# One wait dropped in the opening layernorm, and a closing gating stage moved to GpSimd with more buffers, in an eight-core attention and feed-forward kernel

### What does this kernel compute?

```python
# x: (8, 2048, 1024) f32, one (2048, 1024) slice per core
xn = _layernorm(x, axis=-1)
s = _L0_attn_ref(xn, ...)        # latent attention, 16 heads, causal
g = _silu(_L0_ffn_ref(xn, ...))  # 2 layers: local attention (window 512), gated FFN
x = x + s * g
return x

def _layernorm(x, axis=-1, eps=1e-5):
    m = jnp.mean(x, axis=axis, keepdims=True)
    v = jnp.var(x, axis=axis, keepdims=True)
    return (x - m) / jnp.sqrt(v + eps)
```

### What was edited?

In the opening stage the second copy out of PSUM no longer waits for the first one, but for the transpose alone. The first attention projection waits for the copies of the tiles that it reads in place of the whole stage; the barrier before it stays. In the closing stage the silu scratch becomes two buffers, the product `silu(y) * s` is computed by GpSimd in place of VectorE, and the buffers for the loads of `x` and for the output grow from 2 to 4 tiles. The additions stay on VectorE.

```diff
@@ opening stage
             t_e1 = p.v(lambda e, c=c, tt=tt, pt=pt: e.tensor_copy(
                 out=ych(c, tt * 128, 128), in_=pt), waits=[t_tr])
             t_e2 = p.v(lambda e, c=c, tt=tt, pt=pt: e.tensor_copy(
-                out=xbch(c, tt * 128, 128), in_=pt), waits=[t_e1])
+                out=xbch(c, tt * 128, 128), in_=pt), waits=[t_tr])
             pr_done([b], t_e1)
             pr_done([b], t_e2)
+            xn_tile_tok[tt].append(t_e2)
@@ first projection
-                8, [tok_wkv] + tok_p0,
+                8, [tok_wkv] + sum((xn_tile_tok[4 * sp + i] for i in range(4)), []),
@@ closing stage
-    sg_scr = ar.alloc("sg_scr", [128, T], F32)
+    sg_scr = ar.alloc("sg_scr", [128, 2 * T], F32)
     s_ld = ar.alloc("s_ld", [128, 2 * T], F32)
-    x_ld = ar.alloc("x_ld", [128, 2 * D], F32)
-    o_st = ar.alloc("o_st", [128, 2 * D], F32)
+    x_ld = ar.alloc("x_ld", [128, 4 * D], F32)
+    o_st = ar.alloc("o_st", [128, 4 * D], F32)
...
-        t_si = p.s(lambda e, c=c: e.activation(out=sg_scr[:, :], in_=ych(c), func=AF.Silu,
-                                               bias=0.0, scale=1.0),
-                   waits=y_ready + [prev_silu] + tok_sg[-1:])
-        prev_silu = t_si
-        t_m = p.v(lambda e, c=c, par=par: e.tensor_tensor(
-            out=ych(c), in0=sg_scr[:, :], in1=s_ld[:, par * T:(par + 1) * T], op=ALU.mult),
+        t_si = p.s(lambda e, c=c, par=par: e.activation(
+            out=sg_scr[:, par * T:(par + 1) * T], in_=ych(c), func=AF.Silu,
+            bias=0.0, scale=1.0),
+            waits=y_ready + [sg_rd[par]])
+        t_m = p.g(lambda e, c=c, par=par: e.tensor_tensor(
+            out=ych(c), in0=sg_scr[:, par * T:(par + 1) * T],
+            in1=s_ld[:, par * T:(par + 1) * T], op=ALU.mult),
             waits=[t_si, t_s])
         s_rd[par] = t_m
+        sg_rd[par] = t_m
...
     for tt in range(NTT):
-        par = tt % 2
+        par = tt % 4
         t_x = p.ydma(lambda e, tt=tt, par=par: e.dma_start(
             out=x_ld[:, par * D:(par + 1) * D], in_=x_in[tt * 128:(tt + 1) * 128, :]),
-            waits=[x_rd[par]], chain=f"xs{par}")
+            waits=[x_rd[par]], chain=f"xs{par % 2}")
...
-            ev = p.v(lambda e, c=c, par=par, pt=pt: e.tensor_tensor(
+            eng = p.v if c % 2 == 0 else p.v
+            ev = eng(lambda e, c=c, par=par, pt=pt: e.tensor_tensor(
                 out=o_st[:, par * D + c * 128: par * D + c * 128 + 128], in0=pt,
```

More of the change, by code:

```diff
@@ L348, in build_program @@
     last_tile_tr = [None, None]
+    xn_tile_tok = {}
     _lvl = globals().get("_DEV_P0_LEVEL", 4)
@@ L354, in build_program @@
         xs = xstage[:, b0:b0 + D]
+        xn_tile_tok.setdefault(tt, [])
         tok_xl = p.ydma(lambda e, tt=tt, b0=b0: e.dma_start(
@@ L1740, in build_program @@
     p.barrier()
-    sg_scr = ar.alloc("sg_scr", [128, T], F32)
+    sg_scr = ar.alloc("sg_scr", [128, 2 * T], F32)
     s_ld = ar.alloc("s_ld", [128, 2 * T], F32)
-    x_ld = ar.alloc("x_ld", [128, 2 * D], F32)
-    o_st = ar.alloc("o_st", [128, 2 * D], F32)
+    x_ld = ar.alloc("x_ld", [128, 4 * D], F32)
+    o_st = ar.alloc("o_st", [128, 4 * D], F32)
     s_rd = [None, None]
+    sg_rd = [None, None]
     tok_sg = []
-    prev_silu = None
     for c in range(NCH):
@@ L1754, in build_program @@
             waits=[s_rd[par]] + tok_s_done, chain=f"sr{par}")
-        t_si = p.s(lambda e, c=c: e.activation(out=sg_scr[:, :], in_=ych(c), func=AF.Silu,
-                                               bias=0.0, scale=1.0),
-                   waits=y_ready + [prev_silu] + tok_sg[-1:])
-        prev_silu = t_si
-        t_m = p.v(lambda e, c=c, par=par: e.tensor_tensor(
-            out=ych(c), in0=sg_scr[:, :], in1=s_ld[:, par * T:(par + 1) * T], op=ALU.mult),
+        t_si = p.s(lambda e, c=c, par=par: e.activation(
[5 more added lines that the diff above has]
+            in1=s_ld[:, par * T:(par + 1) * T], op=ALU.mult),
             waits=[t_si, t_s])
         s_rd[par] = t_m
+        sg_rd[par] = t_m
         tok_sg.append(t_m)
-    x_rd = [None, None]
-    o_wr = [None, None]
+    x_rd = [None] * 4
+    o_wr = [None] * 4
     out_toks = []
     for tt in range(NTT):
-        par = tt % 2
+        par = tt % 4
         t_x = p.ydma(lambda e, tt=tt, par=par: e.dma_start(
             out=x_ld[:, par * D:(par + 1) * D], in_=x_in[tt * 128:(tt + 1) * 128, :]),
-            waits=[x_rd[par]], chain=f"xs{par}")
+            waits=[x_rd[par]], chain=f"xs{par % 2}")
         x_rd[par] = t_x
```

### What did one profiled run look like?

How to read it: one execution, slowest core, us unless ns; L and a number is a source line. 1 busy time by engine, 2 the same in 40 slices (tenths; PEclk the granted TensorE clock), 3 DMA queues, 4 the chain that set the end, 5 groups by cost and what they waited for, 6 DMA issues and landing times.

```text
span 3935.6 us, 41526 instructions; the slowest of 8 cores (3896.9 to 3935.6 us)
## 1 busy us (share of the span) xinstructions
PE 2806.2 (71%) x12144; PEld 1201.4 (31%) x12144; DVE 1278.9 (32%) x2614; ACT 1425.8 (36%) x2337; POOL 165.4 (4%) x182
## 2 busy tenths in 40 slices
PE   2376767777778667787487788786777839869853
PEld 1122122222223224442033333333444114324321
DVE  5546760000001564443600100274444531101122
ACT  1110436666673356661033032046674113103110
POOL 0000000000000320000000000040000000000000
PEclk9986697777778865558688888895555959888875
DMA  2310330000002200000163153200000044144234
GB/s 61 67 20 1 91 76 16 25 16 25 17 17 79 61 1 1 1 2 11 23 93 56 28 88 56 54 1 1 1 1 12 0 72 70 30 72 65 35 107 149
DMA packets 100671, 157.57 MB, mean 40 GB/s; under 512 B 14906, under 2 KB 67772, under 8 KB 99434
## 3 DMA queue, kind: packets, MB, share of 16 engines
q0 software_dynamic: 69952, 82.83, 13.5%
q1 hardware_dynamic: 30508, 72.08, 5.7%
HBM read 208.35 MB, written 29.36 MB: 60 GB/s over the span
## 4 chain that ended last, share of the span: by engine, by line
PE 55%; DVE 14%; DMA 11%; ACT 10%; issue 9%; SPq 1%; POOL 1%; DVEq 0%; ACTq 0%; POOLq 0%
PE P L1692 8%; PE P L1634 8%; PE P L1626 8%; PE P L502 4%; PE P L918 4%; PE P L870 4%; DMA w1g<-w 3%; PE P L1390 3%; ACT pn L1336 2%; PE P L1317 2%; PE P L959 2%; DMA x_ld<-x 2%; PE P L1176 2%; DMA w2b<-w 2%; PE P L1494 2%
## 5 line engine op out<-in xcount | busy, mean ns | idle before, releaser
L1626 PE MATMUL P<-hln,w1a 128*128 128x512 bf16 (+1 forms) x1408 | 352.1, 395 | 177.5 <-DMA w1a<-w 177.5
L884 ACT ACTIVATE ptb<-P,misc 128x1024 bf16<-128x1024 f32 (+7 forms) x384 | 322.1, 863 | 137.7 <-PE P L870 81.7
L1634 PE MATMUL P<-hln,w1g 128*128 128x512 bf16 (+1 forms) x1408 | 347.2, 391 | 10.7 <-DMA w1g<-w 10.7
L1645 ACT ACTIVATE asc<-P,lt_g 128x512 bf16<-128x512 f32 (+1 forms) x176 | 120.9, 687 | 580.2 <-PE P L1626 579.0
L1659 DVE TENSOR_TENSOR mid<-asc,glu 128x512 bf16<-128x512 bf16 (+1 forms) x176 | 74.8, 425 | 701.3 <-ACT glu L1652 701.3
L1390 PE MATMUL P<-ptf,v_tok 128*64 128x128 bf16 x1120 | 165.8, 307 | 140.0 <-ACT ptf L228 92.8
L918 PE MATMUL P<-ptb,v 128*65 128x512 bf16 (+3 forms) x640 | 232.1, 435 | 34.7 <-DVE attnT L971 34.2
L1626 PEld LDWEIGHTS P<-hln,w1a 128*128 128x128 bf16 (+1 forms) x1408 | 141.9, 101 | 361.5 <-issue 224.1
L870 PE MATMUL P<-qh,kh 96*128 96x512 bf16 (+3 forms) x640 | 216.1, 408 | 39.8 <-ACT ptb L884 28.5
L971 DVE TENSOR_TENSOR attnT<-P,bcn_sb 64x1024 bf16<-64x1024 f32 x32 | 39.0, 1217 | 612.1 <-ACT bcn_sb L965 612.1
L1344 ACT ACTIVATE pz<-pn,misc 128x640 bf16<-128x640 bf16 (+4 forms) x256 | 194.8, 761 | 98.7 <-DVE misc L1341 70.3
(11 more groups left out here) (203 smaller groups left out, 3588.5 us busy)
## 6 DMA issues: line engine op xcount, KB each, us to landing
w1a<-w POOLq DMA_DIRECT2D x20, 1024.0 KB, 9.7
w1g<-w POOLq DMA_DIRECT2D x20, 1024.0 KB, 13.9
w2a<-w POOLq DMA_DIRECT2D x4, 2816.0 KB, 21.1
w2b<-w POOLq DMA_DIRECT2D x4, 2560.0 KB, 15.7
xstage<-x SPq DMA_DIRECT2D x16, 512.0 KB, 3.4
s_scratch<-s_stage SPq DMA_DIRECT2D x32, 256.0 KB, 2.4
s_ld<-s_scratch SPq DMA_DIRECT2D x8, 1024.0 KB, 5.0
x_ld<-x SPq DMA_DIRECT2D x16, 512.0 KB, 4.0
```

The lines of the kernel that those rows point to most:

```text
L884: ex = p.s(lambda e, pt=pt, off=off, lspan=lspan, pb=pb: e.activation(out=pt_sb[pb][:, 0:lspan], in_=pt[:, off:off + lspan], func=AF.Exp, ...
L1626: sla=sla, hlo=hlo, w1a=w1a: e.matmul(sla[0][0:wdt, sla[1]:sla[1] + 512], w1a[jj][:, k * gw + mi * 128: k * gw + mi * 128 + wdt], hln[:, k ...
L1634: slg=slg, hlo=hlo, w1g=w1g: e.matmul(slg[0][0:wdt, slg[1]:slg[1] + 512], w1g[jj][:, k * gw + mi * 128: k * gw + mi * 128 + wdt], hln[:, k ...
```

### What were the times without the change?

| what | us |
|---|---|
| time, median of 2 runs | 3931.47 (3929.86 to 3933.07) |
| the profiled execution, its own time | 3937.14 |
| its span, slowest core | 3935.6 |
| spans of the 8 cores | 3896.9 to 3935.6 |
| TensorE busy in the span | 2806.2 (71%) |
| VectorE busy | 1278.9 (32%) |
| ScalarE busy | 1425.8 (36%) |
| GpSimd busy | 165.4 (4%) |
| opening stage, 0:162 us: VectorE's copies of L419 and L421 | 33.9 and 35.2 (120 each) |
| closing stage, from 3786.92 to the end: DMA queue share | 47.3% |

### What was expected?

VectorE was taken to bound the opening stage, with everything behind hanging on the barrier. The terms summed as 3931.5 - 23.0 (opening) + 3.4 (closing) = 3911.9 us, predicted as 3912 us, range 3903 to 3924 us.

### What happened to the run time?

New time over old: 0.9937, so faster.

| what | before | after |
|---|---|---|
| time, median | 3936.65 us (33 runs) | 3909.43 us (34 runs) |
| the profiled execution, its own time | 3937.14 us | 3902.37 us |
| its span, slowest core | 3935.6 us | 3900.8 us |
| ratio after to before, 95% interval | | 0.9937 [0.9917, 0.9958] |

The ratio is a gain of 0.63%: 3931.47 x 0.0063 = 24.8 us, with an interval of 16.5 to 32.6 us.

What follows compares the result with a forecast made beforehand.

Steps and rivals of the forecast that it cites:

- The opening term: Opening stage, VectorE's copies out of PSUM: 128 pairs each save a 0.18 us wait, ending the stage 23.0 us earlier.
- the saving would arrive at the end: Barrier after the opening stage: everything behind hangs on it, so the 23.0 us saved arrives at the kernel's end.
- the strongest counter-case: Opening and closing: VectorE's pause paid without the wait too, GpSimd's products 6.5 us each; 18 us lost, 3950 us.
- The closing term: Closing stage: eight GpSimd products of about 4.6 us, with small gaps some 37.5 us, end 3.4 us later.
- the forecast of the sum: Whole kernel: 3931.5 - 23.0 + 3.4 = 3911.9 us, about 0.5% less.

### Why was the prediction right?

The kernel became 0.63% faster (24.8 us, 16.5 to 32.6), and its median is 3909.43 us. 3912 us were forecast, about 0.5% less, within a range of 3903 to 3924 us.

**The main cause** is the wait of VectorE for its own previous result. In the opening stage each of 128 transposed blocks is copied out of PSUM twice, and the second copy, which doesn't read what the first one wrote, waited for the first to complete. With only this wait taken away the kernel took 0.9945 [0.9912, 0.9978] of its time, and the opening stage ended at 145.0 us in place of 170.8. With the wait put back into the changed kernel it ended at 171.0 us and the gain was gone (1.0014 [0.9999, 1.0030]). With a second such wait in all but the first pair of each token tile, 112 more, it ended at 193.7 us. So 128 such waits cost 25.8 us and 112 more cost 22.9 us, 0.20 us each, and the rest of the change, taken together, gave nothing.

**The opening term was a little small.** Forecast were 128 x 0.18 = 23.0 us; 25.8 us were measured. The 0.18 us was the step from first to second copy (0.39 us) less the step from second copy to next first copy (0.21 us), read from rounded single rows, and it took the second step for one that stays. On the mean of all pairs and cores the first step went from 0.389 to 0.201 us and the second one from 0.212 to 0.199 us. That is 0.201 us per pair, and 128 x 0.201 = 25.7 us: the copies alone make up the saving.

**That the saving would arrive at the end** was argued from the barrier. The first weight load moved with it, and in the time of the kernel with only the wait changed, 21.6 us less in all, the 25.8 us lie within the interval (9 to 35 us).

**That the step was a wait for the own result, and not a pause that is paid in any case,** was the doubt behind the strongest counter-case, 3950 us. The rows before the change spoke for the wait: the next first copy started only 0.21 us after the second, although it too waits, for a transpose that is done by then. The two kernels with one wait fewer and one more per pair settled it, since the slow step went and came with the wait. The Trainium skill, on its page "VectorE: DVE Perf Modes", section "The DRAIN you can't avoid", says that eight copies took 13.88 us with a semaphore after each and with one after the last alone, so that the semaphore costs nothing extra. By that figure its copies took 1.7 us each (an estimate). For the copies of 128x128 here, with bars of 0.28 us, the measurement differs: 0.20 us from start to start without the wait, 0.39 to 0.40 us with it.

**The closing term had the right sign and was too small.** Forecast were 3.4 us, from eight products of 4.6 us on GpSimd and 0.6 us of gaps. Measured: the products took 39.7 us in place of 33.9, 5.9 us more. The product itself was well estimated by four times the 1.153 us of a bf16 product (4.51 us measured, 4.6 forecast). The gaps were not, and they are the term that was mis-sized: the eight fill 8 x 4.51 = 36.1 us, which leaves 39.7 - 36.1 = 3.6 us. The step that failed is the assumption that the loads of `s` stay hidden. A load goes out when the product two chunks before it ends, and takes about 5 us to land. Before, silu and product alternated, and from there to the product that needs the load 6.6 us passed (3796.29 + 2.29 = 3798.6 us to 3805.2 us):

```profile
3796.29 2.29 DVE L1759 TENSOR_TENSOR y<-sg_scr,s_ld 128x2048 f32<-128x2048 f32 x1 [2.17 <-ACT sg_scr L1755]
...
3805.22 2.29 DVE L1759 TENSOR_TENSOR y<-sg_scr,s_ld 128x2048 f32<-128x2048 f32 x1 [2.17 <-ACT sg_scr L1755]
```

With the silu hidden only the one product in between is left, 4.5 us. The Trainium skill, in "GPSIMD Engine Reference", section "Elementwise — side-by-side cycle accounting", lists 4497 ns and 2293 ns for an f32 addition of 2048 elements per partition on GpSimd and VectorE; the trace agrees for the product, with 4514 and 2293 ns.

**That the move to GpSimd loses and the second silu buffer gains** was not separated in the forecast. With the product back on VectorE and the rest of the change kept, the products took 28.5 us and the kernel 0.9915 [0.9897, 0.9933] of its time before. No kernel had the second silu buffer as its only new thing; by this one it brings 33.9 - 28.5 = 5.4 us in this stretch (the only other new thing there that could touch it, the larger buffers, comes into play behind the products), and GpSimd costs 11.2 us in it. VectorE had room: its eight products fill 18.3 of the 33.9 us before.

**The four-tile buffers and the finer waits brought nothing,** as forecast. A load of `x` stands in the same in-order queue behind the store of the tile before, and with two or four buffers it is issued 0.4 us after that store. The stretch behind the products took 109.6 us in the changed kernel, 110.5 us with two-tile buffers, and 111.0 to 112.4 us in all the others, on either size of buffer. The finer waits stand behind a barrier that waits for all of it.

**Summed by stages** the change is -26.3 us in the opening, +5.9 us in the products and -1.8 us behind them, 22.2 us less, inside the interval of the time. Forecast were -23.0, +3.4 and 0. So the forecast of the sum, 19.6 us less, came close in part by luck: the first two terms were each too small by 2.5 to 3.3 us, in opposite directions. The stage between, whose work is the same, differs by 11.3 us in the two profiles; the same kernel profiled twice differed there by 11.8 us, and the mean span of the cores over all executions compared is 22.0 us less, which leaves little for that stage.

### What carries over to other kernels?

On an engine that bounds its stage, look for an instruction that waits for its own engine's previous result, and ask whether it reads that result. If not, drop the wait: here that gave 0.20 us for each of 128 small copies, and the start-to-start times of neighbours without the wait had shown most of it before the change. Ask what a move to another engine relieves: here VectorE was busy for 18.3 of 33.9 us, the slower engine lengthened the stretch by 11.2 us, and the second buffer that came with it was the part that gained. Here a deeper buffer did nothing for a load that stands in one in-order queue behind a store that depends on the work itself.

### What was not expected?

Hiding the silu exposed the loads: 3.6 us of waiting on the mean of the cores. A load had 6.6 us to land while silu and product alternated, and has 4.5 us since the silu is hidden, although the product itself takes twice as long.

With VectorE's products of 2.29 us, the gaps alternate between 0.2 to 0.6 us and 2.9 to 4.1 us on the slowest core: the two loads in flight land close together, and then both buffers are used up.
